# A recommendation tower on one core: transposes placed later, one table in plain fp32, b2 by a float32r product, subtractions spread out

## The chip, the cores and the metric

One core of a Trainium2 chip. The metric is the device time of one execution in microseconds, lower is better. Profiles are of one execution, and their times start with the span.

## What is computed

For 512 samples there are 26 embedding tables of 128 columns (1000 to 125000 rows) and a dense feature vector of 128. Everything is fp32.

```python
e = stack([tbl_s[ids[:, s]] for s in range(26)], axis=1)       # 512 x 26 x 128
combined = concatenate([dense[:, None, :], e], axis=1)          # 27 vectors for each sample
inter = einsum('bfd,bgd->bfg', combined, combined)              # all products of two of them
z = concatenate([dense, inter[:, iu, ju], dense], axis=1)       # upper triangle, without the diagonal
h = maximum(z @ W_top1 + b_top1, 0)                             # 512 wide
h = maximum(h @ W_top2 + b_top2, 0)                             # 256 wide
y = h @ W_top3
```

## The kernel before

The batch is four tiles of 128 samples. All 27 vectors of a sample must stand as columns in the tile `et` (128 partitions = the vector's 128 elements). They come there in two ways.

**One-hot tables.** Twelve small tables (`ONEHOT`, padded to 1024 rows) are read whole, and the look-up is a matrix product with a one-hot matrix. A table is eight chunks of 128 rows, so there are 96 chunks, `("oh", 0)` to `("oh", 95)`. For a chunk VectorE compares the ids with the row numbers and writes a 128x512 tile `onehot` (L560), in a ring of eight (`OH_SLOTS`): chunk x waits until TensorE is done with chunk x - 8. So that float32r products lose nothing, each table is split in two halves of 512 columns, `("split", h)`: ScalarE rounds raw to `tab_hi` (L500), VectorE subtracts it from raw into `tab_lo` (L547), and TensorE makes two float32r products per chunk into one PSUM bank (L403, L405). After a table's eighth chunk, ScalarE or VectorE (`ONEHOT_BY`) copies the bank to `et` (L506, L590), `("copy", i)`. Two banks alternate. `chunk` already has a branch for tables in `PLAIN` (one fp32 product straight from raw), which no table takes.

**Gathered tables.** Fourteen tables are read by indirect DMA, 56 gathers of 128 rows in all, issued one by one by GpSimd (L371). They fall into 16 groups, four for a tile (4, 4, 3 and 3 tables): groups 0 to 3 are tile 0. There are ten buffers (`GATHER_SLOTS`). `("group", g)` on TensorE waits for all gathers of the group and for the copy of group g - 1, since all groups use PSUM bank 4, and transposes 3 or 4 blocks (L415). ScalarE or VectorE (`GROUP_BY`) copies them to `et` (L515, L594).

**Products and layers.** `("gram", n, piece)` multiplies each sample's 27 columns with themselves, tile n in eight pieces; tile 0 takes two samples at a time (L435), the others one (L439). It waits for all one-hot copies and for the tile's four groups. `evac` copies a quarter of the samples (four copies, L525 or L604, by `EVAC_BY`) to `g_sb`, then `select` on VectorE overwrites parts by a mask (three instructions, L614). `("mlp1", t, c)` is the first layer in four blocks for a tile, five fp32 products each (L456), and needs all selects of the tile; ScalarE's `relu` follows (L534). `bias2` puts b2 into PSUM by a product of the identity with b2 spread over all partitions (L465, fp32), `mlp2` adds four products (L473), and VectorE finishes with w3 (L619).

**Order.** Nothing is scheduled at run time. `PE_ORDER`, `ACT_ORDER` and `DVE_ORDER` are the orders of the work on TensorE, ScalarE and VectorE, written out by hand; semaphores join them. TensorE first makes 30 transposes of the identity (`warm`). The loads (ids, tables, weights, b2 last of all) go through SyncE's queue, where the ids of table i wait for the one-hots of table i - 4, and a table waits for the split of the table five before it.

Of the kernel before, what the change touches and what calls it, by code (L numbers as in the profile page):

```python
# [4 lines left out]
P = 128  # L5
# [13 lines left out]
PLAIN = []  # L19
# [7 lines left out]
OH_SLOTS = 8  # L27
IDS_SLOTS = 4
# [25 lines left out]
SPG = 4  # L54
# [8 lines left out]

PIECE = 4
# [10 lines left out]
def slot_pairs(z):  # L75
# [10 lines left out]
EVAC_BY = ["AAAV", "AAAA", "VAVA", "VAAA"]  # L86

GROUP_BY = "AAAAAAAAAAVAVAAV"
ONEHOT_BY = "AAAAAAAAAAAV"
# [26 lines left out]
    ("zeros",), ("split", 0), ("split", 1), ("split", 2), ("split", 3), ("split", 4), ("split", 5), ("copy", 0),  # L116
# [35 lines left out]
def build(nc, dense_t, ids, ids_t, tables, oh_tables, w1g, w1d, b1_t, w2, b2, w3, out):  # L152
# [4 lines left out]
    with ctx:  # L157
# [68 lines left out]
        def bank(b):  # L226
            return acc[:, b * 512:(b + 1) * 512]
# [57 lines left out]
        def h2_bank():  # L285
            return bank(5)
# [392 lines left out]
```

## Time and profile before

| | us |
|---|---|
| median of three timed runs | 119.74 |
| lowest, highest | 118.23, 121.43 |
| profiled execution, its own time | 116.58 |
| its span, from the first to the last instruction | 114.8 |
| busy: TensorE, VectorE, GpSimd, ScalarE | 100.1, 81.2, 69.1, 61.7 |

The profiled execution is shorter than each of the timed ones. Sums are made against its span; 1.8 us of its time lie outside. TensorE ("PE") reports an fp32 product as two records, a transpose and a float32r product as one. The records of matmuls overlap, so the price of one is the distance from start to start. "issue" is time in which an engine waited for nothing that the profile shows.

### The profile page before, as it was taken

How to read it: one execution, taken by the hardware profiler on the slowest of the kernel's cores; microseconds unless marked ns; L12 is line 12 of the kernel's file. 1: busy time of each engine (PE TensorE's matmuls, PEld its weight loads, DVE VectorE, ACT ScalarE, POOL GpSimd, SP SyncE). 2: the span in 40 equal slices, each digit the busy share in tenths (PEclk: the TensorE clock that was granted, in tenths of full speed). 3: DMA queues.
4: the chain of work that ended last, by engine and by line, in shares of the span. 5: the costliest groups of instructions: out<-in, count | busy, mean ns of one | idle time of the engine just before them, and what ended most of it. 6: DMA issues, size and time to landing. Idle time of an engine off the chain costs nothing.

```text
span 114.8 us, 3369 instructions
## 1 busy us (share of the span) xinstructions
PE 100.1 (87%) x1374; PEld 85.1 (74%) x1374; DVE 81.2 (71%) x206; ACT 61.7 (54%) x116; POOL 69.1 (60%) x64
## 2 busy tenths in 40 slices
PE   4946999967069999999999989769999999999991
PEld 4935888753057888886888779569988998987990
DVE  4399999999806999999999614868701896098001
ACT  7944697858022795886356031978632840293220
POOL 3778788887777777778788777777774000000000
PEclk9999999999967999999999999999999999999999
DMA  1699997976867189799211121232122000000000
GB/s 47 214 392 388 398 339 201 316 286 118 318 216 267 59 286 282 236 336 222 69 30 46 26 70 47 51 71 53 47 64 56 9 0 6 0 6 6 0 0 1
DMA packets 7135, 16.00 MB, mean 139 GB/s; under 512 B 1872, under 2 KB 2128, under 8 KB 7120
## 3 DMA queue, kind: packets, MB, share of 16 engines
q1 hardware_dynamic: 5328, 12.12, 31.2%
q0 software_dynamic: 1792, 3.67, 11.4%
q8 instruction: 11, 0.18, 0.7%
q14 instruction: 4, 0.03, 0.1%
HBM read 15.78 MB, written 0.00 MB: 138 GB/s over the span
## 4 chain that ended last, share of the span: by engine, by line
PE 41%; POOL 31%; issue 10%; DMA 7%; ACT 5%; DVE 3%; DVEq 0%
POOL gathered L371 31%; PE acc L456 15%; DMA gathered<-in_tbl,ids_i 5%; PE acc L439 5%; ACT g_sb L525 5%; PE acc L405 5%; PE acc L403 5%; PE acc L473 5%; PE acc L435 4%; PE acc L415 3%; DVE g_sb L614 2%; DMA ids_i<-in_ids 2%; DVE et L590 1%; PE acc L465 1%; DVE acc L619 0%
## 5 line engine op out<-in xcount | busy, mean ns | idle before, releaser
L371 POOL DMA_INDIRECT gathered<-in_tbl,ids_i x56 | 68.1, 1215 | 18.1 <-issue 16.8
L560 DVE TENSOR_SCALAR onehot<-ids_bc,rowid 128x512 fp32r<-128x512 int32 x96 | 40.3, 485 | 5.2 <-PE acc L405 3.4
L403 PE MATMUL acc<-onehot,tab_hi 128*128 128x512 f32 x96 | 39.4, 411 | 3.0 <-DVE tab_lo L547 2.6
L405 PE MATMUL acc<-onehot,tab_lo 128*128 128x512 f32 x96 | 38.3, 399 | 0.0
L403 PEld LDWEIGHTS acc<-onehot,tab_hi 128*128 128x128 f32 x96 | 18.6, 194 | 7.4 <-DVE tab_lo L547 2.9
L405 PEld LDWEIGHTS acc<-onehot,tab_lo 128*128 128x128 f32 x96 | 18.6, 194 | 3.6
L515 ACT ACTIVATE et<-acc 128x512 f32<-128x512 f32 (+1 forms) x13 | 13.4, 1028 | 10.5 <-PE acc L415 10.4
L525 ACT ACTIVATE g_sb<-acc 27x128 f32<-27x128 f32 x48 | 12.9, 268 | 9.4 <-PE acc L435 4.4
L506 ACT ACTIVATE et<-acc 128x512 f32<-128x512 f32 x11 | 12.6, 1142 | 9.7 <-PE acc L405 9.7
L500 ACT ACTIVATE tab_hi<-raw 128x512 fp32r<-128x512 f32 x24 | 14.7, 641 | 5.5 <-DMA raw<-in_oh_tables 3.7
L456 PE MATMUL acc<-g_sb,w_sb 128*128 128x128 f32 x128 | 16.9, 275 | 0.0
L547 DVE TENSOR_TENSOR tab_lo<-raw,tab_hi 128x512 fp32r<-128x512 f32 x24 | 15.6, 683 | 1.0 <-ACT tab_hi L500 0.9
L614 DVE COPY_PREDICATED g_sb<-in_ring,acc 27x128 f32<-27x128 int32 x48 | 14.2, 296 | 2.6 <-ACT g_sb L525 1.6
L456 PEld LDWEIGHTS acc<-g_sb,w_sb 128*128 128x128 f32 x128 | 15.6, 192 | 0.0
L415 PE MATMUL acc<-ident,gathered 128*128 128x128 f32 x56 | 9.2, 283 | 5.3 <-DMA gathered<-in_tbl,ids_i 5.3
L534 ACT ACTIVATE h1t_sb<-acc,b_sb 128x128 f32<-128x128 f32 x16 | 5.7, 365 | 13.0 <-PE acc L456 12.9
L415 PEld LDWEIGHTS acc<-ident,gathered 128*128 128x128 f32 x56 | 6.7, 143 | 7.6 <-issue 6.5
L439 PE MATMUL acc<-et 128*32 128x27 f32 x768 | 9.8, 195 | 0.9 <-issue 0.7
L439 PEld LDWEIGHTS acc<-et 128*32 128x32 f32 x768 | 8.3, 110 | 3.0 <-issue 2.0
L619 DVE SCALAR_TENSOR_TENSOR acc<-acc,w_bc 128x256 f32<-128x256 f32 x4 | 1.7, 432 | 12.1 <-PE acc L473 12.1
L604 DVE COPY g_sb<-acc 27x128 f32<-27x128 f32 x16 | 4.6, 286 | 4.7 <-PE acc L439 3.8
L473 PE MATMUL acc<-w_sb,h1t_sb 128*128 128x256 f32 x32 | 7.7, 382 | 0.0
(28 smaller groups left out, 54.3 us busy)
## 6 DMA issues: line engine op xcount, KB each, us to landing
raw<-in_oh_tables SPq DMA_DIRECT2D x12, 512.0 KB, 5.5
ids_bc<-in_ids_t SPq DMA_DIRECT2D x12, 256.0 KB, 4.4
w_sb<-in_w1g SPq DMA_DIRECT2D x4, 256.0 KB, 5.5
gathered<-in_tbl,ids_i POOLq DMA_INDIRECT x56, 4.2
w_sb<-in_w SPq DMA_DIRECT2D x1, 512.0 KB, 6.0
dense<-in_dense_t SPq DMA_DIRECT2D x1, 256.0 KB, 6.0
w_sb<-in_w1d SPq DMA_DIRECT2D x1, 256.0 KB, 4.7
raw<-in_w1d SPq DMA_DIRECT2D x1, 256.0 KB, 4.9
```

The source lines that it names most:

```text
L371: pool.indirect_dma_start(out=gathered[:, g % GATHER_SLOTS, a * DIM:(a + 1) * DIM], out_offset=None, in_=tables[s], in_offset=bass.Indirec ...
L403: nc.tensor.matmul(oh_bank(i), tab_hi[:, h % TAB_SLOTS, cc * DIM:(cc + 1) * DIM], rows, start=(c == 0), stop=False)
L405: last = nc.tensor.matmul(oh_bank(i), tab_lo[:, h % TAB_SLOTS, cc * DIM:(cc + 1) * DIM], rows, start=False, stop=(c == CHUNKS - 1))
L415: last = nc.tensor.transpose(bank(4)[:, a * P:(a + 1) * P], gathered[:, g % GATHER_SLOTS, a * DIM:(a + 1) * DIM], ident[:, :])
L439: last = nc.tensor.matmul(gram_dst(n, s, j), e, e[:, 0:F], start=True, stop=True)
L456: last = nc.tensor.matmul(h1_bank(c), w1_sb[:, k, c * P:(c + 1) * P], x, start=(n == 0), stop=(n == KT))
L473: last = nc.tensor.matmul(h2_ps, h1t_sb[:, t % 2, c, :], w2_sb[:, c, :], start=False, stop=(c == BLOCKS - 1))
L500: nc.scalar.activation(tab_hi[:, h % TAB_SLOTS, :], raw[:, raw_slot(i), half * HALF:(half + 1) * HALF], ACT.Copy)\
L525: last = nc.scalar.activation(g_block(n, s, q), gram_block(n, s, SPAN + KT * q), ACT.Copy)
L547: nc.vector.tensor_tensor(tab_lo[:, h % TAB_SLOTS, :], raw[:, raw_slot(i), half * HALF:(half + 1) * HALF], f32(tab_hi[:, h % TAB_SLOTS, :] ...
L560: nc.vector.tensor_scalar(onehot[:, x % OH_SLOTS, :], ids_bc[:, i % IDS_SLOTS, :], rowid[:, c:c + 1], None, ALU.is_equal).then_inc(onehot_ ...
L614: last = nc.vector.copy_predicated(g_block(n, s, q), mask, gram_block(n, s, KT * q))
```

## The change

- `PLAIN = [0]`: the first one-hot table (eight chunks) has no splits. TensorE multiplies raw with the one-hots in fp32. 22 splits remain, renumbered, so `("split", 0)` is now of the second table. The raw buffer of table 0 is free when its eight chunks are done.
- `PE_ORDER`: groups 0 to 9 stood behind chunks 8, 19, 26, 33, 44, 55, 63, 71, 83 and 95. Groups 0 to 5 now stand behind chunks 18, 31, 39, 56, 60 and 69, group 6 behind chunk 95, groups 7 to 9 among the pieces of gram 0. The later ones and the layers are shuffled a little.
- `DVE_ORDER`: splits stand alone, in pairs, and once three of them with one one-hot between; before, runs of four, three and two. VectorE copies table 10 and groups 5, 7, 10, 12, 14 and 15 (before: table 11 and groups 10, 12 and 15).
- b2: `bias2` is gone. `mlp2` starts with a float32r product of `b2_rows` (ones in rows 0 and 64, else zero, filled by VectorE at the start) with `b2_split` (upper half b2 rounded by ScalarE, lower half the rest, subtracted by VectorE).
- `y_terms`: VectorE's last step writes its products to SBUF rather than to PSUM.
- `HALVED = 0`, so the new halves of a table (`half_chunk`) are not used. `GRAM_AFTER` states the same waits of gram on selects as before.

```diff
-PLAIN = []
+PLAIN = [0]
+HALVED = 0
+GRAM_AFTER = [None, None, 0, 1]
-EVAC_BY = ["AAAV", "AAAA", "VAVA", "VAAA"]
-GROUP_BY = "AAAAAAAAAAVAVAAV"
-ONEHOT_BY = "AAAAAAAAAAAV"
+EVAC_BY = ["AAAV", "AVVA", "AAAA", "AVAA"]
+GROUP_BY = "AAAAAVAVAAVAVAVV"
+ONEHOT_BY = "AAAAAAAAAAVA"
 PE_ORDER = [
     ("warm", 30), ("oh", 0), ("oh", 1), ("oh", 2), ("oh", 3), ("oh", 4), ("oh", 5), ("oh", 6), ("oh", 7), ("oh", 8),
-    ("group", 0), ("oh", 9), ("oh", 10), ("oh", 11), ("oh", 12), ("oh", 13), ("oh", 14), ("oh", 15), ("oh", 16),
-    ("oh", 17), ("oh", 18), ("oh", 19), ("group", 1), ("oh", 20), ("oh", 21), ("oh", 22), ("oh", 23), ("oh", 24),
...
+    ("oh", 93), ("oh", 94), ("oh", 95), ("group", 6), ("gram", 0, 0), ("gram", 0, 1), ("group", 7), ("gram", 0, 2),
+    ("gram", 0, 3), ("group", 8), ("gram", 0, 4), ("gram", 0, 5), ("gram", 0, 6), ("group", 9), ("gram", 0, 7),
+    ("gram", 1, 0), ("gram", 1, 1), ("group", 10), ("gram", 1, 2), ("gram", 1, 3), ("gram", 1, 4), ("gram", 1, 5),
+    ("group", 11), ("gram", 1, 6), ("gram", 1, 7), ("mlp1", 0, 0), ("mlp1", 0, 1), ("group", 12), ("gram", 2, 0),
+    ("gram", 2, 1), ("mlp1", 0, 2), ("mlp1", 0, 3), ("gram", 2, 2), ("gram", 2, 3), ("mlp2", 0), ("group", 13),
+    ("mlp1", 1, 0), ("gram", 2, 4), ("gram", 2, 5), ("gram", 2, 6), ("group", 14), ("gram", 2, 7), ("mlp1", 1, 1),
+    ("mlp1", 1, 2), ("group", 15), ("mlp1", 1, 3), ("gram", 3, 0), ("gram", 3, 1), ("gram", 3, 2), ("gram", 3, 3),
+    ("mlp2", 1), ("mlp1", 2, 0), ("gram", 3, 4), ("gram", 3, 5), ("gram", 3, 6), ("mlp1", 2, 1), ("gram", 3, 7),
+    ("mlp1", 2, 2), ("mlp1", 2, 3), ("mlp2", 2), ("mlp1", 3, 0), ("mlp1", 3, 1), ("mlp1", 3, 2), ("mlp1", 3, 3),
+    ("mlp2", 3),
 ]
 ACT_ORDER = [
...
+    ("split", 18), ("group", 4), ("copy", 7), ("split", 19), ("split", 20), ("split", 21), ("copy", 8), ("b2_hi",),
+    ("copy", 9), ("copy", 11), ("group", 6), ("group", 8), ("group", 9), ("evac", 0, 0), ("evac", 0, 1),
...
 DVE_ORDER = [
-    ("ring",), ("oh", 0), ("oh", 1), ("oh", 2), ("oh", 3), ("oh", 4), ("oh", 5), ("oh", 6), ("oh", 7), ("split", 0),
-    ("split", 1), ("split", 2), ("split", 3), ("oh", 8), ("oh", 9), ("oh", 10), ("split", 4), ("split", 5),
...
+    ("ring",), ("b2_rows",), ("oh", 0), ("oh", 1), ("oh", 2), ("oh", 3), ("oh", 4), ("oh", 5), ("oh", 6), ("oh", 7),
+    ("oh", 8), ("oh", 9), ("oh", 10), ("split", 0), ("split", 1), ("oh", 11), ("oh", 12), ("oh", 13), ("split", 2),
...
+    ("oh", 90), ("oh", 91), ("oh", 92), ("copy", 10), ("oh", 93), ("oh", 94), ("oh", 95), ("dense_sum",),
+    ("group", 5), ("b2_lo",), ("group", 7), ("evac", 0, 3), ("select", 0, 0), ("group", 10), ("select", 0, 1),
...
-            def bias2(t):
-                if t == 0:
-                    pe.wait_ge(small_in, 48)
-                else:
-                    pe.wait_ge(y_ready, t)
-                nc.tensor.matmul(h2_bank()[:, 0:H2], ident[:, :], b2_bc[:, :], start=True, stop=False)
-
             def mlp2(t):
                 if t == 0:
                     pe.wait_ge(w2_in, 16)
-                h2_ps = h2_bank()[:, 0:H2]
+                    pe.wait_ge(b2_rows_ready, 3)
+                    pe.wait_ge(b2_lo_ready, 1)
+                else:
+                    pe.wait_ge(y_ready, t)
+
+                nc.tensor.matmul(h2_bank(), b2_rows[:, :], b2_split[:, :], start=True, stop=False)
+                h2_ps = h2_bank()
+            def b2_hi():
+                act.wait_ge(small_in, 48)
+                nc.scalar.activation(b2_split[:, :], b2_bc[:, :], ACT.Copy).then_inc(b2_hi_ready, 1)
+            def b2_rows_set():
+
+                nc.vector.memset(f32(b2_rows[:, :]), 0.0).then_inc(b2_rows_ready, 1)
+                dve.wait_ge(b2_rows_ready, 1)
+                nc.vector.memset(f32(b2_rows[0:1, :]), 1.0).then_inc(b2_rows_ready, 1)
+                nc.vector.memset(f32(b2_rows[P // 2:P // 2 + 1, :]), 1.0).then_inc(b2_rows_ready, 1)
+
+            def b2_lo():
+                dve.wait_ge(b2_hi_ready, 1)
+                nc.vector.tensor_tensor(b2_split[P // 2:P, :], b2_bc[P // 2:P, :], f32(b2_split[P // 2:P, :]),
+                                        ALU.subtract).then_inc(b2_lo_ready, 1)
```

## Rows read from the trace of the kernel before

**Rows 1.** The page's first part: busy time, share of the span, instructions.
```profile
PE 100.1 (87%) x1374; PEld 85.1 (74%) x1374; DVE 81.2 (71%) x206; ACT 61.7 (54%) x116; POOL 69.1 (60%) x64
```
**Rows 2.** Timeline of TensorE: start, us, instructions, idle time before and its releaser.
```profile
9.53 0.50 PE L403 MATMUL acc<-onehot,tab_hi 128*128 128x512 f32 x1 [2.64 <-DVE tab_lo L547]
...
23.97 0.52 PE L415 MATMUL acc<-ident,gathered 128*128 128x128 f32 x3 [0.93 <-DMA gathered<-in_tbl,ids_i]
...
32.49 0.79 PE L415 MATMUL acc<-ident,gathered 128*128 128x128 f32 x3 [4.19 <-DMA gathered<-in_tbl,ids_i]
```
**Rows 3.** Stretch after the longest wait: length, busy times, granted clock, DMA.
```profile
32.50:35.90 3.40, 3.40 (x10) 2.82 (x11) 0.83 (x2) 1.48 (x2) 2.76 (x3) 0.51 0.85 318
```
**Rows 4.** Timeline of VectorE in the one-hot phase and at its end.
```profile
5.62 3.25 DVE L560 TENSOR_SCALAR onehot<-ids_bc,rowid 128x512 fp32r<-128x512 int32 x8 [1.76 <-DMA ids_bc<-in_ids_t]
...
20.71 2.48 DVE L547 TENSOR_TENSOR tab_lo<-raw,tab_hi 128x512 fp32r<-128x512 f32 x4
...
34.18 0.69 DVE L560 TENSOR_SCALAR onehot<-ids_bc,rowid 128x512 fp32r<-128x512 int32 x1 [3.03 <-PE acc L405]
...
47.86 1.89 DVE L547 TENSOR_TENSOR tab_lo<-raw,tab_hi 128x512 fp32r<-128x512 f32 x3
...
52.83 1.29 DVE L547 TENSOR_TENSOR tab_lo<-raw,tab_hi 128x512 fp32r<-128x512 f32 x2
...
65.41 1.03 DVE L590 COPY et<-acc 128x512 f32<-128x512 f32 x1 [0.96 <-PE acc L405]
```
**Rows 5.** Chain that ended last, float32r products of 512 columns: one of 48.
```profile
56.03 0.23 PE acc L405
```
**Rows 6.** Timeline of GpSimd: gathers, one instruction each; the last two rows enclose 18.
```profile
8.51 2.39 POOL L371 DMA_INDIRECT gathered<-in_tbl,ids_i  x1 [0.30 <-issue]
...
12.55 1.39 POOL L371 DMA_INDIRECT gathered<-in_tbl,ids_i  x1 [0.30 <-issue]
...
20.42 3.69 POOL L371 DMA_INDIRECT gathered<-in_tbl,ids_i  x1 [0.30 <-issue]
...
27.80 1.28 POOL L371 DMA_INDIRECT gathered<-in_tbl,ids_i  x1 [0.30 <-issue]
...
31.18 0.94 POOL L371 DMA_INDIRECT gathered<-in_tbl,ids_i  x1 [0.30 <-issue]
...
48.37 0.99 POOL L371 DMA_INDIRECT gathered<-in_tbl,ids_i  x1 [0.30 <-issue]
...
52.55 2.48 POOL L371 DMA_INDIRECT gathered<-in_tbl,ids_i  x1 [0.30 <-issue]
...
65.58 0.94 POOL L371 DMA_INDIRECT gathered<-in_tbl,ids_i  x1 [0.30 <-issue]
...
86.80 0.94 POOL L371 DMA_INDIRECT gathered<-in_tbl,ids_i  x1 [0.30 <-issue]
```
**Rows 7.** The tile gathered from 62 to 90 us.
```profile
DMA to landing us min/median/max: 2.4/2.6/3.5
```
**Rows 8.** Timeline of ScalarE: the first casts, waiting for the first table.
```profile
6.96 1.15 ACT L500 ACTIVATE tab_hi<-raw 128x512 fp32r<-128x512 f32 x2 [1.22 <-DMA raw<-in_oh_tables]
```
**Rows 9.** Chain that ended last, its end: start, us, what, records.
```profile
105.52 4.73 PE acc L456 x40
110.25 0.43 PE acc L465 x2
```
**Rows 10.** Timeline of TensorE: five wide gram pieces, and five narrow ones.
```profile
66.69 2.54 PE L435 MATMUL acc<-et 128*64 128x54 f32 x80 [0.45 <-DVE et L590]
...
98.76 1.67 PE L439 MATMUL acc<-et 128*32 128x27 f32 x160
```
**Rows 11.** The page's costliest groups: busy, mean ns, idle before.
```profile
L525 ACT ACTIVATE g_sb<-acc 27x128 f32<-27x128 f32 x48 | 12.9, 268 | 9.4 <-PE acc L435 4.4
L614 DVE COPY_PREDICATED g_sb<-in_ring,acc 27x128 f32<-27x128 int32 x48 | 14.2, 296 | 2.6 <-ACT g_sb L525 1.6
```
**Rows 12.** The tile of b2 spread over the partitions: its load.
```profile
DMA to landing us min/median/max: 6.9/6.9/6.9
```

More of the change, by code:

```diff
@@ L27 @@
 OH_SLOTS = 8
+HALVED = 0
+COPIES = [(i, None) for i in range(NOH - HALVED)] + [(i, h) for h in range(2 if HALVED else 0)
+                                                     for i in range(NOH - HALVED, NOH)]
+COPIES_DONE = [len(COPIES) - (HALVED if t < TILES // 2 else 0) for t in range(TILES)]
 IDS_SLOTS = 4
@@ L126 @@
-    ("relu", 3, 0), ("relu", 3, 1), ("relu", 3, 2), ("relu", 3, 3),
+    ("zeros",), ("split", 0), ("split", 1), ("split", 2), ("split", 3), ("copy", 0), ("split", 4), ("split", 5),
+    ("split", 6), ("split", 7), ("copy", 1), ("group", 0), ("split", 8), ("split", 9), ("copy", 2), ("split", 10),
+    ("dense",), ("split", 11), ("copy", 3), ("group", 1), ("split", 12), ("split", 13), ("copy", 4), ("group", 2),
+    ("split", 14), ("copy", 5), ("split", 15), ("split", 16), ("split", 17), ("copy", 6), ("group", 3),
@@ L127 @@
+    ("relu", 2, 2), ("relu", 2, 3), ("evac", 3, 3), ("relu", 3, 0), ("relu", 3, 1), ("relu", 3, 2), ("relu", 3, 3),
 ]
 DVE_ORDER = [
[L130 to L131 removed]
[12 rows of a table removed]
[L144 to L145 removed]
@@ L149 @@
+    ("select", 1, 1), ("select", 1, 2), ("select", 1, 3), ("mlp2", 0), ("group", 14), ("select", 2, 0),
+    ("select", 2, 1), ("group", 15), ("select", 2, 2), ("select", 2, 3), ("mlp2", 1), ("evac", 3, 1),
+    ("select", 3, 0), ("select", 3, 1), ("select", 3, 2), ("select", 3, 3), ("mlp2", 2), ("mlp2", 3),
 ]
@@ L227, in bank, with half_cols, half_bank @@
             return acc[:, b * 512:(b + 1) * 512]
+        def half_cols(half):
+            return slice(0, OH_COLS) if half is None else slice(half * OH_COLS // 2, (half + 1) * OH_COLS // 2)
+        def half_bank(i, half):
+            return oh_bank(i) if half is None else bank((6, 2)[half] + i % 2)[:, 0:OH_COLS // 2]
         def oh_bank(i):
@@ L285, in h2_bank @@
         def h2_bank():
-            return bank(5)
+            return bank(5)[:, 0:H2]
         PIECES = list(range(NOH))
@@ L407, in chunk, with half_chunk @@
                 last.then_inc(chunk_done, 1)
+            def half_chunk(x, half):
+                i, c = divmod(x, CHUNKS)
+                if c == 0 and half == 0:
+                    for e, count in copied_by(ONEHOT_BY, i - 1):
+                        pe.wait_ge(oh_copied[e], count)
+                cols = slice(half * OH_COLS // 2, (half + 1) * OH_COLS // 2)
+                rows = onehot[:, x % OH_SLOTS, cols]
+                h = SPLITS.index((i, 2 * c // CHUNKS))
+                pe.wait_ge(tab_lo_ready, h + 1)
+                pe.wait_ge(onehot_ready, x + 1)
+                cc = c % (CHUNKS // 2)
+                nc.tensor.matmul(half_bank(i, half), tab_hi[:, h % TAB_SLOTS, cc * DIM:(cc + 1) * DIM], rows,
+                                 start=(c == 0), stop=False)
+                last = nc.tensor.matmul(half_bank(i, half), tab_lo[:, h % TAB_SLOTS, cc * DIM:(cc + 1) * DIM], rows,
+                                        start=False, stop=(c == CHUNKS - 1))
+                if c == CHUNKS - 1:
+                    last.then_inc(half_done, 1)
             def group(g):
@@ L475, in mlp2 @@
                 last.then_inc(h2_ready, 1)
-            steps = {"warm": warm, "oh": chunk, "group": group, "gram": gram, "mlp1": mlp1, "bias2": bias2,
+            steps = {"warm": warm, "oh": chunk, "half": half_chunk, "group": group, "gram": gram, "mlp1": mlp1,
                      "mlp2": mlp2}
@@ L623, in _ @@
             steps = {"split": split, "oh": onehots, "copy": copy_onehot, "dense_sum": dense_sum,
-                     "group": group, "evac": evac, "select": select, "ring": ring, "mlp2": mlp2}
+                     "group": group, "evac": evac, "select": select, "ring": ring, "mlp2": mlp2,
+                     "b2_rows": b2_rows_set, "b2_lo": b2_lo}
             for kind, *at in DVE_ORDER:
```

69 lines of the change are left out of this document (32 added, 37 removed), and 42 rows, old and new, of tables (DVE_ORDER, PE_ORDER).

## The prediction

> **What bounds the kernel now.** I read the page's busy times first. TensorE is busy 87% of the span [rows 1], so each microsecond in which it neither works nor runs at full clock is a candidate, and so is each microsecond of work added to it. Next the timeline of TensorE, looking only at rows with an idle time in front. In the one-hot phase (9.5 to 65.2 us) it waits 2.64 us for the first split table, 0.93 us for the gathers of group 2 and 4.19 us for those of group 3 [rows 2]. During the long wait nothing is multiplied, and after it the granted clock is 0.51 of full speed for 3.4 us [rows 3]: half of 3.4 is another 1.7 us.
>
> Then VectorE's timeline. Without waits it paces the phase: 8 one-hots take 3.25 us (0.405 each), 4 subtractions 2.48 us (0.62 each) [rows 4]. That is 8 x 0.405 + 2 x 0.62 = 4.48 us per table, against 16 products at 0.23 us = 3.7 us on TensorE [rows 5]. VectorE can run at most eight one-hots ahead, so TensorE's wait for group 3 comes back as an idle 3.03 us of VectorE [rows 4].
>
> Last GpSimd's timeline. Its 56 gathers follow one another with 0.30 us between them, and none waits for a transpose. Once the one-hots are over, 18 gathers leave one every 1.25 us, from 65.58 to 86.80 [rows 6], and land 2.4 to 3.5 us (median 2.6) after issue [rows 7]. This is a fixed supply: group 11 is complete at about 71.8, group 12 at 76.8, group 14 at 85.6, group 15 at 89.3. Before, TensorE comes to group 15 at about 93.2, so the supply has some 4 us in hand there. A tail that starts earlier meets it.
>
> **The change, part by part.**
>
> *First table in plain fp32 (PLAIN).* Its splits go: 2 x 0.62 us off VectorE, and two casts off ScalarE, which has room. TensorE need only wait for the raw table, landed at 6.96 [rows 8], not for cast and subtraction: it starts at about 7.0 instead of 9.53. The price of an fp32 product of 512 columns does not stand in the trace. An fp32 product of 256 columns is two records, 0.43 us [rows 9]; one of 128 columns is two of the 40 in 4.73 us, 0.24 us [rows 9]. Columns set it, so I take 0.86 us; below, 0.46 (as cheap as the split pair [rows 5]), above, 4 x 0.24 = 0.96. Eight cost 6.9 us, so table 0 ends at 13.9 (10.7 to 14.7) against 9.53 + 3.7 = 13.2. Standing alone it is a loss of 0.7 us on TensorE; it pays because VectorE is the pacer. Raw slot 0 comes free at 13.9 instead of 10, so the sixth table's load starts 4 us later; the slot's next user on TensorE comes after 28, which hides it.
>
> *Transposes later.* Group 3 moves from behind chunk 33 to behind chunk 56, group 2 from 26 to 39. TensorE reaches group 2 at about 29 and group 3 at about 38.5, where before they were complete at 23.9 and 32.4 [rows 2]. The 0.93, the 4.19 and the half clock go. With them goes VectorE's 3.03.
>
> *The one-hot phase by VectorE.* It starts at 5.62, as before, since the three small fills for the b2 rows fit into the 1.76 us it waits for ids [rows 4]. Then 96 x 0.405 = 38.9, 22 x 0.62 = 13.6, the copy of table 10 that it now makes in between 1.03 (as the copy at 65.41 [rows 4]), and 0.3 for short waits while TensorE chews on table 0: 59.5 us. TensorE's own sum is 7.0 + 6.9 + 88 x 0.456 + 22 transposes at 0.11 = 56.4, so VectorE decides. The last chunk ends at 60.0, not 65.2.
>
> *What now queues at the seam.* Group 6 follows on TensorE. It shares one PSUM bank with group 5, whose copy VectorE makes behind the last one-hot and the sum of w1 (two inputs of 512 columns, as a subtraction 0.62 [rows 4]): 59.5 + 0.62 + 1.03 = 61.2. TensorE idles 1.2 us, transposes 3, and gram 0 starts at 61.7 against 66.69 [rows 10]. Gain at this point: 5.0 us. Another new wait: ScalarE's cast of b2 stands before the copies of tables 9 and 11 and needs b2, the last small load, which took 6.9 us to land [rows 12]. It is issued some 3 us (six loads) behind the last ids load, and that waits for the 64th one-hot: 5.62 + 0.3 + 64 x 0.405 + 19 x 0.62 = 43.6, so b2 is in at about 53.5. Copy 9 must be done for chunk 88 at 55.6, and is at about 55.0. If the load is 2 us later, 1.0 us of the phase is lost, but the tail waits for gathers anyway.
>
> *The tail.* A wide gram piece is 0.51 us (five in 2.54 [rows 10]); a narrow one 0.33 (five in 1.67 [rows 10]) to 0.5, I use 0.38, and the same in both kernels; an mlp1 block 4.73 / 4 = 1.18 at the end and 1.12 in the middle; an mlp2 four products of 256 columns, 1.73 [rows 9]; a ScalarE evacuation of one sample row 4 x 0.268 = 1.1, a select 3 x 0.296 = 0.93 [rows 11]. Walking PE's new list: groups 6 to 9 and gram 0 until 67.1; group 10 waits to 68.2 (1.1 us after two gram 1 pieces take most of it: idle 0.3); gram 1 pieces to 69.9; group 11 waits to 71.8 (idle 1.9); two pieces; mlp1 of tile 0 waits for its last select, 73.4, since group 10's copy now stands among the selects; two blocks to 75.7; group 12 waits to 76.8 (idle 1.1). Then 12.2 us of work (gram 2 in part, six mlp1 blocks and one mlp2, groups 13 and 14, with 0.4 us of waiting for group 14) bring it to group 15 at about 89.1, complete at 89.3. Behind it: one mlp1 block, gram 3, mlp2 1, four blocks, mlp2 2, to 102.2; the evacuations and selects of gram 3 (5.1 us from its last matmul at 100.43 to 105.52 before [rows 9, 10], now with ScalarE taking three rows and VectorE one, 98.3 to 103.4) hold mlp1 of tile 3 until 103.5. Before it started at 105.52 [rows 9]. Gain at this point: 2.0 us; 3.0 of the 5.0 were given back to the gathers.
>
> *b2 by float32r.* The product was two records, 0.43 us [rows 9]; a float32r one of 256 columns is not in the trace; half of the 512-column record is 0.11, the upper bound is 0.43. Only the last of four lies on the ending chain: gain 0.3 (0 to 0.4). Sum with the gathers unmoved: 114.8 - 2.0 - 0.3 = 112.5.
>
> *At most two subtractions in a row.* This acts on the supply. A gather takes 0.94 us with VectorE quiet (31.18) and 1.28 beside one-hots (27.80). Beside four subtractions in a row it took 3.69; beside three 0.99; beside two 1.39 and 2.48 [rows 4, 6]. So runs of four cost 2.4 us over the 1.28, pairs 0.1 or 1.2. Before has two runs of four (the other, beside the gather at 8.51, cost 1.1 over), one of three (-0.3), two pairs (0.1, 1.2): 4.5 in all. The new list has seven runs of two or three: 7 x 0.1 to 7 x 1.2, so the supply moves between 3.8 earlier and 3.9 later. The quick gathers during VectorE's stall are lost (four at +0.33), and as many microseconds come back since one-hots end 4.3 us sooner: zero. I take 0.8 earlier, a little to the side of the rows with fewer long runs. Up to about 1 us of that arrives at the end, because the select chain (73.4 above) and the final chain stop it: best 111.0.
>
> VectorE's subtraction reads two SBUF tensors. The Trainium skill, page "SBUF — State Buffer", section "Who interferes with whom", says that such an instruction contends only with GpSimd reads and infers that descriptor generation, needing the write side, is left alone, while one-input operations in a two-port mode do block it. The 0.99 us beside three subtractions and the 1.28 beside one-hots agree; the 3.69 beside four speaks against it [rows 6]. By that rule the cap brings nothing and the sum stays at 112.5.
>
> **Total.** Span 111.8 by my value, 3.0 us less. The profiled execution took 116.58 for its span of 114.8; the median of the three timed runs is 119.74, 3.2 us more. I carry the difference over: 119.74 - 3.0 = 116.7, and put the forecast at 116.5 because part of the extra may be longer group 3 waits, which go.
>
> **Rivals.**
> 1. *The cap brings nothing or the supply slips by up to 2 us.* For it: pairs that cost 1.2, the rule above, and VectorE busy without pause in 31 to 36. Span 112.5 to 114.5, time 117.4 to 119.4: within 2%.
> 2. *The supply is 1.5 us or more earlier, and the timed runs lose their excess too.* Span 111.0, time 114.0 to 115.9. For it: 3.69 and 2.48 us gathers are few and long.
> 3. *Slower: a wait in the tail long enough to cost the clock.* Groups 11 and 12 already keep TensorE idle 1.9 and 1.1 us. If the supply slips 3.9, the full price of seven pairs, one wait passes 4 us, like the 4.19 of before, and 3.4 us at 0.51 clock follow [rows 2, 3], 1.7 more: 112.5 + 3.9 + 1.7 = 118.1, time 123.0. It decides from a slip of about 3.2. Against it: that every pair be as bad as the worst.
> 4. *The change doesn't do what it says:* fp32 products cost the upper bound and the copy 9 wait bites, so the phase ends no earlier than 63; the tail's own waits swallow that. Span 113.5 to 115, within 2%.
>
> **How the numbers follow.** Forecast 0.45 (own range 115.9 to 117.3), rival 1 0.25, rival 2 0.15, rival 3 0.08, rival 4 0.07. Faster by over 2% (below 117.3; 2% is about what a measurement of this kernel can tell): forecast and rival 2, 0.60. Within 2%: rivals 1 and 4 and a slip that stops short of rival 3, 0.31. Slower: 0.09. The range runs from rival 2's bottom, 114.0, to rival 1's top, 119.4, and leaves out rival 3 and part of 4.
>
> **What would show it.** Right: first one-hot matmul near 7.0 and table 0 in about 6.9 us; no gather wait of TensorE before group 10; full clock from 28 to 60; VectorE's last one-hot near 59.5; gram 0 near 61.7; new waits at groups 11 and 12 in the tail; last gather issued between 85 and 87; mlp1 of tile 3 from about 102.7. Wrong: gathers longer than 1.5 us beside pairs of subtractions and a last issue after 88; a 512-column fp32 product over 1 us; a clock under 1.00 in the tail.

## The result and the profile after

The changed kernel took 122.37 us (median of 4 executions, 121.15 to 123.1) against 118.98 us for the kernel before (4 executions): ratio 1.034, 95% interval 1.018 to 1.051. By the medians the ratio is 1.028. It was forecast at 116.5 us. Medians here and below are over all executions of a set; a ratio with an interval goes by the fast ones alone, those within 1.5% of their kernel's fastest.

First the page of the changed kernel: busy time, then the granted clock in slices of 3.03 us each (9 is 90% of full speed or more, 5 is half), then the chain that ended last.

```profile
span 121.3 us, 3364 instructions
PE 107.0 (88%) x1370; PEld 87.5 (72%) x1370; DVE 82.3 (68%) x211; ACT 58.5 (48%) x112; POOL 77.6 (64%) x64
PEclk9999999999999999999999555556999999999999
POOL gathered L392 53%; PE acc L496 11%; DMA gathered<-in_tbl,ids_i 5%; PE acc L479 4%; PE acc L512 4%; ACT g_sb L568 2%; PE acc L455 2%; DMA ids_i<-in_ids 2%; DVE g_sb L665 1%; PE acc L508 1%; DVE y_terms L682 0%; ACT h1t_sb L581 0%; DVEq L165 0%
```

The third line answers to [rows 3]: the fall of the clock has moved from the one-hot phase into the tail and is longer. In the last line, the gathers (L392, before L371) make up 53% of the chain. GpSimd is busy for 8.5 us more, with the same 56 gathers. Its timeline shows where, and answers to [rows 6]:

```profile
26.52 3.07 POOL L392 DMA_INDIRECT gathered<-in_tbl,ids_i  x1 [0.30 <-issue]
...
31.89 3.67 POOL L392 DMA_INDIRECT gathered<-in_tbl,ids_i  x1 [0.30 <-issue]
...
42.74 5.14 POOL L392 DMA_INDIRECT gathered<-in_tbl,ids_i  x1 [0.30 <-issue]
48.19 1.60 POOL L392 DMA_INDIRECT gathered<-in_tbl,ids_i  x1 [0.30 <-issue]
50.10 6.33 POOL L392 DMA_INDIRECT gathered<-in_tbl,ids_i  x1 [0.30 <-issue]
...
95.25 0.94 POOL L392 DMA_INDIRECT gathered<-in_tbl,ids_i  x1 [0.30 <-issue]
```

And VectorE over the same time, in answer to [rows 4]:

```profile
42.53 5.24 DVE L607 TENSOR_SCALAR onehot<-ids_bc,rowid 128x512 fp32r<-128x512 int32 x13
47.68 1.29 DVE L594 TENSOR_TENSOR tab_lo<-raw,tab_hi 128x512 fp32r<-128x512 f32 x2
48.89 0.48 DVE L607 TENSOR_SCALAR onehot<-ids_bc,rowid 128x512 fp32r<-128x512 int32 x1
49.28 0.69 DVE L594 TENSOR_TENSOR tab_lo<-raw,tab_hi 128x512 fp32r<-128x512 f32 x1
49.89 6.42 DVE L607 TENSOR_SCALAR onehot<-ids_bc,rowid 128x512 fp32r<-128x512 int32 x16
56.23 1.11 DVE L641 COPY et<-acc 128x512 f32<-128x512 f32 x1
```

The gather of 5.14 us ends at 47.88, 0.20 us after the subtraction at 47.68 has begun; that of 6.33 ends at 56.43, 0.20 after the copy at 56.23. Each lasted as long as the run of one-hots beside it, 13 and 16 of them. In the tail TensorE then waits for the late gathers, and its clock falls. It is idle for 3.44 us before group 8. Up to 66 us, well into this wait, the granted clock is 1.00; from 68 to 82 us it is 0.50, which is 1.2 of 2.4 GHz. The second row below takes in both levels, hence its mean of 0.66. Its columns are length, busy times of TensorE, its weight loads, VectorE, ScalarE and GpSimd, granted clock, DMA share and GB/s.

```profile
67.96 1.09 PE L455 MATMUL acc<-ident,gathered 128*128 128x128 f32 x4 [3.44 <-DMA gathered<-in_tbl,ids_i]
```
```profile
61.40:78.50 17.10, 10.82 (x261) 9.12 (x261) 3.78 (x9) 5.38 (x15) 13.01 (x14) 0.66 0.22 55
```

The one-hot phase itself came out as worked out ahead. TensorE starts on table 0 at 7.04, and the 16 records end where the next begin, at 13.61 (0.82 us a product). No gather makes it wait before 62 us. The end of the chain:

```profile
112.40 4.73 PE acc L496 x40
117.13 0.12 PE acc L508
117.26 1.74 PE acc L512 x8
```

Against [rows 9], the two records of b2 (0.43 us) are one of 0.12, and all stands 6.9 us later.

### The profile page after: what moved, and what is told of

Its sections match the earlier page's. It is cut to its first block, busy times and chain, and to the rows that moved or that the text cites. A ratio compares the mean times of both kernels' runs of the same rounds, so it can differ in the third digit from the quotient of the medians.

```text
span 121.3 us, 3364 instructions
## 1 busy us (share of the span) xinstructions
PE 107.0 (88%) x1370; PEld 87.5 (72%) x1370; DVE 82.3 (68%) x211; ACT 58.5 (48%) x112; POOL 77.6 (64%) x64
## 3 DMA queue, kind: packets, MB, share of 16 engines
q0 software_dynamic: 1792, 3.67, 10.8%
## 4 chain that ended last, share of the span: by engine, by line
POOL 53%; PE 23%; issue 12%; DMA 6%; ACT 3%; DVE 1%; DVEq 0%
POOL gathered L392 53%; PE acc L496 11%; DMA gathered<-in_tbl,ids_i 5%; PE acc L479 4%; PE acc L512 4%; ACT g_sb L568 2%; PE acc L455 2%; DMA ids_i<-in_ids 2%; DVE g_sb L665 1%; PE acc L508 1%; DVE y_terms L682 0%; ACT h1t_sb L581 0%; DVEq L165 0%
## 5 line engine op out<-in xcount | busy, mean ns | idle before, releaser
L392 POOL DMA_INDIRECT gathered<-in_tbl,ids_i x56 | 76.6, 1367 | 18.1 <-issue 16.4
L424 PE MATMUL acc<-onehot,tab_hi 128*128 128x512 f32 x88 | 35.7, 406 | 1.2 <-DVE onehot L607 1.1
L426 PE MATMUL acc<-onehot,tab_lo 128*128 128x512 f32 x88 | 34.5, 392 | 0.0
L424 PEld LDWEIGHTS acc<-onehot,tab_hi 128*128 128x128 f32 x88 | 16.5, 188 | 7.1 <-DVE tab_lo L594 3.0
L539 ACT ACTIVATE tab_hi<-raw 128x512 fp32r<-128x512 f32 x22 | 13.6, 638 | 12.3 <-PE acc L426 7.2
L558 ACT ACTIVATE et<-acc 128x512 f32<-128x512 f32 (+1 forms) x10 | 10.3, 1028 | 17.7 <-PE acc L455 17.6
L426 PEld LDWEIGHTS acc<-onehot,tab_lo 128*128 128x128 f32 x88 | 16.5, 188 | 3.0 <-issue 0.2
L455 PE MATMUL acc<-ident,gathered 128*128 128x128 f32 x56 | 10.7, 315 | 8.0 <-DMA gathered<-in_tbl,ids_i 7.4
L645 DVE COPY et<-acc 128x384 f32<-128x384 f32 (+1 forms) x6 | 5.5, 915 | 6.8 <-PE acc L455 6.7
L682 DVE SCALAR_TENSOR_TENSOR y_terms<-acc,w_bc 128x256 f32<-128x256 f32 x4 | 1.7, 425 | 9.8 <-PE acc L512 9.8
```

Source lines behind the costliest of these rows:

```text
L392: pool.indirect_dma_start(out=gathered[:, g % GATHER_SLOTS, a * DIM:(a + 1) * DIM], out_offset=None, in_=tables[s], in_offset=bass.Indirec ...
L424: nc.tensor.matmul(oh_bank(i), tab_hi[:, h % TAB_SLOTS, cc * DIM:(cc + 1) * DIM], rows, start=(c == 0), stop=False)
L426: last = nc.tensor.matmul(oh_bank(i), tab_lo[:, h % TAB_SLOTS, cc * DIM:(cc + 1) * DIM], rows, start=False, stop=(c == CHUNKS - 1))
L455: last = nc.tensor.transpose(bank(4)[:, a * P:(a + 1) * P], gathered[:, g % GATHER_SLOTS, a * DIM:(a + 1) * DIM], ident[:, :])
L539: nc.scalar.activation(tab_hi[:, h % TAB_SLOTS, :], raw[:, raw_slot(i), half * HALF:(half + 1) * HALF], ACT.Copy)\
```

## Experiments

Theory 1: a gather started beside one-hots may be held, that is, not end until VectorE runs something that is not a one-hot, so long runs cost long gathers. An instruction put into such a run to end it is called an opening below. Rivals: table loads come closer together and slow the gathers (A); the subtractions hold them (B); one part of the change alone, above all the fp32 table, makes the loss (C).

"Last issue" below is the start of the 56th gather in the profiled execution. It was 86.80 before and 95.25 after.

**An opening behind every fourth one-hot (a_gap4).**

```diff
+            def pause(k):
+                nc.vector.tensor_tensor(pause_sb[:, k * CHUNKS:(k + 1) * CHUNKS], rowid[:, :], rowid[:, :], ALU.subtract)
 DVE_ORDER = [ ...
-    ("oh", 63), ("oh", 64), ("oh", 65), ("oh", 66), ("oh", 67), ...
+    ("oh", 63), ("oh", 64), ("oh", 65), ("oh", 66), ("pause", 6), ("oh", 67), ...
```

> The changed kernel with one more tiny instruction on VectorE (a 128x8 subtraction of two SBUF tensors into a scratch tile, 14 of them) behind every fourth one-hot of an unbroken run, so that no run is longer than four. Theory 1 (a gather that falls badly is held until VectorE runs something other than a one-hot, so the runs of 13 and 16 one-hots cost 5.1 and 6.3 us gathers): no gather over about 2.3 us, the last gather is issued near 87 rather than 95.3, span about 112 to 114, ratio to before about 0.97 to 0.99. Rival A (the gathers are late because the table loads now come closer together in the DMA queues): the gathers between 26 and 57 us stay as long as 3 to 6 us, last issue 94 to 96, span 120 to 122. Both expect the one-hot phase some 1 us longer.

115.03 us (4 executions, 114.08 to 115.74), before 118.5 in the same set. Last issue 87.87, span 113.9, clock 1.00 nearly throughout. Rival A expected a last issue of 94 to 96 with the loads as they were. This is one profile and one set of four, though, and what the changed kernel does by itself comes out further below. Gathers of this kernel, and VectorE beside the longest:

```profile
48.80 2.07 POOL L395 DMA_INDIRECT gathered<-in_tbl,ids_i  x1 [0.30 <-issue]
51.17 1.58 POOL L395 DMA_INDIRECT gathered<-in_tbl,ids_i  x1 [0.30 <-issue]
53.06 3.02 POOL L395 DMA_INDIRECT gathered<-in_tbl,ids_i  x1 [0.31 <-issue]
```
```profile
52.63 1.66 DVE L610 TENSOR_SCALAR onehot<-ids_bc,rowid 128x512 fp32r<-128x512 int32 x4
54.21 0.15 DVE L614 TENSOR_TENSOR pause_sb<-rowid 128x8 f32<-128x8 f32 x1
54.29 1.67 DVE L610 TENSOR_SCALAR onehot<-ids_bc,rowid 128x512 fp32r<-128x512 int32 x4
55.88 0.15 DVE L614 TENSOR_TENSOR pause_sb<-rowid 128x8 f32<-128x8 f32 x1
```

"No gather over 2.3 us" was missed: the gather at 53.06 went past the opening at 54.21 and ended just behind that at 55.88. So a held gather can pass one opening; it did not pass the second.

**Subtractions spread evenly, nothing added (a_even).** One subtraction in front of every fourth one-hot.

> The changed kernel with VectorE's subtractions spread evenly, one in front of every fourth one-hot (nothing added, 22 subtractions as before), so that runs of one-hots are four long except the first. Theory 1 (gathers are held until something other than a one-hot runs): no gather over about 2.3 us, last issue near 88 to 90, span about 113 to 115. Rival A (table loads): last issue 94 to 96, span 120 to 122. Rival B (it is the subtractions, two in SBUF inputs, that hold gathers): the sum of subtraction time is the same, so the last issue stays about 95.

119.31 us (118.67 to 119.8), before 118.5. Last issue 90.81: none of the three expectations. No gather is held past 2.7 us, but from 14.46 to 38.52 twelve in a row take 1.88. The first two, and VectorE beside them:

```profile
14.46 1.88 POOL L392 DMA_INDIRECT gathered<-in_tbl,ids_i  x1 [0.30 <-issue]
16.65 1.88 POOL L392 DMA_INDIRECT gathered<-in_tbl,ids_i  x1 [0.31 <-issue]
```
```profile
14.75 0.68 DVE L594 TENSOR_TENSOR tab_lo<-raw,tab_hi 128x512 fp32r<-128x512 f32 x1
15.35 1.66 DVE L607 TENSOR_SCALAR onehot<-ids_bc,rowid 128x512 fp32r<-128x512 int32 x4
16.94 0.68 DVE L594 TENSOR_TENSOR tab_lo<-raw,tab_hi 128x512 fp32r<-128x512 f32 x1
```

They start every 2.19 us, which is 4 x 0.396 + 0.605, the time from start to start of four one-hots and a subtraction: each meets the same pattern again. And 1.88 is 1.28 + 0.605, a gather beside one-hots plus the whole subtraction. In these rows the gather begins in the last one-hot before a subtraction and gets no further while that runs. The same sum gives two gathers of the kernel before [rows 6]: 1.28 + 4 x 0.605 = 3.70 for the 3.69, 1.28 + 2 x 0.605 = 2.49 for the 2.48. A group of four tables is then late in the one-hot phase too: TensorE waits 4.22 us for its gathers at 49.80.

**One part alone, and all but one part (b_plain, a_noplain).**

```diff
-PLAIN = []
+PLAIN = [0]
```

in the kernel before, its two splits taken out of the orders; and the reverse in the changed kernel.

> The kernel before with one part of the change: the first table in plain fp32 (its splits left out, the others renumbered), all orders otherwise as before. Theory 1 (gathers suffer where VectorE never pauses): TensorE still waits for group 3 here, so VectorE pauses, but it has runs of 13 and 12 one-hots; a moderate loss at most, last gather issue 86 to 91, span 113 to 118. Rival C (the fp32 table alone makes the loss, through TensorE or the later raw slot): span 119 or more.

115.96 us (6 executions, 115.25 to 118.11), last issue 88.43. One gather here does not follow theory 1. It begins in the fourth of 13 unbroken one-hots and ends at 37.38, 0.20 us into the thirteenth, so a hold can also end inside a run:

```profile
33.72 3.66 POOL L370 DMA_INDIRECT gathered<-in_tbl,ids_i  x1 [0.30 <-issue]
```
```profile
32.41 5.23 DVE L559 TENSOR_SCALAR onehot<-ids_bc,rowid 128x512 fp32r<-128x512 int32 x13
37.56 0.68 DVE L546 TENSOR_TENSOR tab_lo<-raw,tab_hi 128x512 fp32r<-128x512 f32 x1
```

> The changed kernel without one part: the first table is split again like the others (PLAIN empty, its two splits put in front), transposes late, b2 and all else as changed. Theory 1: VectorE still runs without a pause from about 15 to 60 us, so gathers are still held in the runs of 13 and 16, last issue 93 to 97, span 119 to 123. Rival C (the fp32 table makes the loss): last issue near 88, span 113 to 116.

116.9 us (116.26 to 118.21), last issue 85.10, before 118.5 in both. Neither set shows the loss, which speaks against rival C as far as sets of six and four executions can. But what theory 1 expected of the second failed too: with VectorE as busy, and with the same runs of 13 and 16, no gather was over 2.1 us.

**Openings in the two longest runs alone; a single one (a_long, a_shift).** Six tiny subtractions in the runs of 13 and 16, or one in front of one-hot 20.

> The changed kernel with the tiny subtraction only inside the runs of 13 and 16 one-hots (behind every fourth, six in all). Theory 1 (a held gather waits for the end of the run): nothing changes before 46 us, the gathers of 5.1 and 6.3 us become at most 2.3, last issue near 95.3 - 7 = 88 to 90, span 113 to 116, ratio to before 0.96 to 0.99. If these two are not the seat of the loss, the last issue stays over 92.

> The changed kernel with one single tiny subtraction on VectorE, in front of one-hot 20; all runs stay as long as they were. Theory 1 with run length alone: last issue stays 94 to 97, span 120 to 122. Theory 1 with phase (whether a gather is held depends on where in a one-hot of 0.396 us it starts; 4 x 0.396 = 1.58 is also the distance of two unheld gathers, so a phase once taken repeats itself): a shift of a tenth of a microsecond is enough to move every later gather to another place, so the last issue can come out anywhere from 84 to 97 and the long gathers stand at other places than 42.7 and 50.1.

a_long: 117.32 us (114.95 to 119.0), before 117.84; last issue 89.71, in place of 5.14 and 6.33 us gathers of 3.0 at most (2.3 were expected). a_shift: 120.3 us, 115.94 to 122.27 for one and the same program; last issue 93.21 with gathers of 5.14 and 7.03 us in the long runs, the same places. The one opening left the two longest holds in their places, and run length decided how long they were; two shorter ones went (1.88 and 1.69 us in place of 3.07 and 3.67). But the scatter asked for another question: is it the program that holds gathers, or the execution?

**More openings; openings without the change (a_gap2, b_gap4).** The same edit, behind every second one-hot, and in the kernel before.

> As a_gap4, but the tiny subtraction behind every second one-hot of a run. Theory 1: gathers at most about 1.6 us, but VectorE, which paces the one-hot phase, gets some 20 more instructions of about 0.1 us: gram 0 starts 1.5 to 2 us later than in a_gap4 (61.99), last issue 84 to 87, span 112 to 115, within 1% of a_gap4. If gathers are not better than with every fourth, the opening is not what they wait for.

> The kernel before with the tiny subtraction behind every fourth one-hot of a run (13 of them), nothing of the change. Theory 1: its gathers of 2.4 to 3.7 us beside runs go, group 3 comes earlier, the 4.2 us wait and the half clock of TensorE shrink or vanish; the timed runs scatter less (before: 115.4 to 122.9) and lie at 114 to 117, ratio 0.96 to 0.99. If holds depend on the change alone, nothing moves: ratio 1.00.

a_gap2: 115.78 us (115.49 to 116.95), last issue 86.26, span 113.8; its longest gather takes 2.47 us, not 1.6 as expected. b_gap4: 117.76 us, before 117.84, ratio 1.004 (0.973 to 1.034), though its last issue came at 85.14. The 4.19 us wait for gathers is gone (1.24 and 1.63 us in its place), yet the kernel before gains nothing from it, against what was expected. In its tail TensorE waits for no gather: span minus last issue is 30.5 us there and 26.0 in a_gap4. Its scatter (115.94 to 121.16) did not shrink either. So what scatters the kernel before isn't shown: these four executions speak against holds, and the kernel itself has one profile alone, from a short execution.

**The changed kernel again (after_again), the openings again, and every third (a_gap4_again, a_gap3).**

> The changed kernel itself once more, to see how far one and the same program scatters. If gathers are held by the phase in which they meet VectorE's one-hots, and that phase is drawn anew in each execution (loads land a little earlier or later), single runs spread over several us, mostly above the kernel before: 116 to 123, median 120 to 122.5. If the holds belong firmly to this program, all runs lie within 1.5 us around 122.4.

116.99 us median, 112.0 to 120.74 in 12 executions, where 120 to 122.5 was expected; before 117.38 in the same set (22 executions, 114.95 to 123.31). The medians are level, 0.997. The ratio with an interval, 0.980 (0.973 to 0.987), rests on few executions of this program (112.0 and 113.17). So the program that had lost 3% now loses nothing. The profiled execution is the fastest of all:

```profile
47.16 2.39 POOL L392 DMA_INDIRECT gathered<-in_tbl,ids_i  x1 [0.30 <-issue]
49.85 1.19 POOL L392 DMA_INDIRECT gathered<-in_tbl,ids_i  x1 [0.30 <-issue]
51.34 1.28 POOL L392 DMA_INDIRECT gathered<-in_tbl,ids_i  x1 [0.30 <-issue]
52.93 1.28 POOL L392 DMA_INDIRECT gathered<-in_tbl,ids_i  x1 [0.30 <-issue]
54.51 1.28 POOL L392 DMA_INDIRECT gathered<-in_tbl,ids_i  x1 [0.30 <-issue]
```
```profile
49.65 6.42 DVE L607 TENSOR_SCALAR onehot<-ids_bc,rowid 128x512 fp32r<-128x512 int32 x16
```

The same run of 16 one-hots, again 0.20 us old when a gather starts: 1.19 us here, 6.33 in the first profile. The stretches (same columns as before) of the first execution and of this one:

```profile
26.50:57.90 31.40, 30.22 (x135) 23.15 (x134) 31.40 (x71) 16.61 (x22) 28.48 (x10) 1.00 0.62 190
```
```profile
26.30:57.30 31.00, 29.78 (x133) 22.90 (x132) 31.00 (x70) 16.59 (x22) 25.56 (x18) 1.00 0.66 210
```

VectorE is busy without a gap in both; GpSimd gets 10 gathers done in the one and 18 in the other. The DMA share is the higher (0.66 against 0.62, 210 against 190 GB/s) where the gathers are short, the opposite of what rival A needs; and the long holds end with VectorE's runs. Rival A falls. Last issue was 83.91, span 110.2: 11.3 us earlier and 11.1 us shorter than in the first profile.

> The changed kernel with the tiny subtraction behind every fourth one-hot once more, for an interval: median 114.5 to 116, spread under 2.5 us, ratio to before 0.965 to 0.985, ratio to the changed kernel about 0.95. A hold can last four one-hots at most, so it should scatter least.

115.88 us (12 executions, 113.91 to 118.31), ratio to before 0.992 (0.984 to 1.000). The spread is 4.4 us where under 2.5 was expected, and the ratio is less good. In its profile the last issue is at 90.15, with two gathers of 3.02 us: a hold can last past an opening more than once in an execution.

> Between a_gap4 and a_gap2: the tiny subtraction behind every third one-hot of a run. Last issue 85 to 88, span 112 to 114, median 114 to 116. Worth having if it beats every fourth by over 0.5 us; the tail is bound by 16 gathers at 1.25 us and the work behind them, so not much is left.

115.39 us (6 executions, 114.24 to 116.53), last issue 87.35, ratio 0.988 (0.978 to 0.997).

**One-hots by a two-input instruction (a_twoin).**

```diff
-                nc.vector.tensor_scalar(onehot[:, x % OH_SLOTS, :], ids_bc[:, i % IDS_SLOTS, :],
-                                        rowid[:, c:c + 1], None, ALU.is_equal).then_inc(onehot_ready, 1)
+                v = rowid[:, c:c + 1]
+                rows = bass.AP(v.tensor, v.offset, [v.ap[0], [0, OH_COLS]])
+                nc.vector.tensor_tensor(onehot[:, x % OH_SLOTS, :], ids_bc[:, i % IDS_SLOTS, :], rows,
+                                        ALU.is_equal).then_inc(onehot_ready, 1)
```

> The changed kernel with each one-hot made by an instruction of two SBUF inputs (ids and the row number spread over 512 columns) rather than one input and a scalar per partition. It should take about 0.60 us like a subtraction rather than 0.396, so the one-hot phase is 19 us longer and the kernel slower, 125 to 135 us. What is asked is the gathers: if it is the one-input one-hot that holds them, every gather is 0.94 to 1.1 us and the last is issued at 2.9 + 55 x 1.25 to 1.35 = 72 to 77. If any busy VectorE holds them, they stay at 1.3 us and more with long ones among them.

134.38 us, one execution. The gathers of this kernel, by their tile (shortest, median and longest in ns, first and last start), and its one-hots on the page:

```profile
L392 POOL DMA_INDIRECT gathered<-in_tbl,ids_i x56: 941/947/1102, 2.9 to 71.9; - x56
```
```profile
L609 DVE TENSOR_TENSOR onehot<-ids_bc,rowid 128x512 fp32r<-128x512 int32 x96 | 61.0, 699 | 1.1 <-DMA ids_bc<-in_ids_t 1.1
```

VectorE is busier than ever (104 us), yet no gather takes over 1.10 us and the last is issued at 71.91. So a gather is slowed or held only where one-input one-hots run; a busy VectorE or subtractions by themselves do neither. Rival B falls for the holds of 5.14 and 6.33 us, beside which no subtraction ran. It does not fall altogether: a gather that begins in the last one-input one-hot before a subtraction takes its 0.605 us more (a_even). On the loads this run says little, as its one-hot phase is some 20 us longer and spreads them out. Nor does it separate the number of inputs from the speed of the instruction (0.396 us against about 0.60), as both changed together.

**The changed kernel on another chip, and gathers tied to one-hots (after_third, a_gate).** For a_gate, each gather from 3 to 33 waits in addition for a count of finished one-hots.

```diff
+                    if n < len(GATHER_AFTER) and GATHER_AFTER[n] > 0:
+                        pool.wait_ge(onehot_ready, GATHER_AFTER[n])
```

> The changed kernel a third time. If the time is drawn anew in each execution, the runs scatter over 112 to 121 again with a median of 116 to 119. If there is something that holds for a whole launch (the first four executions were all at 121.2 to 123.1, none of the next twelve was over 120.8), the runs of this launch sit closely together somewhere between 112 and 123.

121.54 us (6 executions, 118.7 to 124.05), before 119.87: neither a median of 116 to 119 nor runs that sit closely together. Last issue 92.91.

> The changed kernel with each of the gathers 3 to 33 waiting in addition for a count of finished one-hots (the counts at which the same gathers started in the execution with a span of 110.2 us), so that a gather can only start at a fixed place within a one-hot. Theory 1 (the phase decides whether a gather is held): the lottery ends. Either the place is good, gathers in runs take 1.2 to 1.3 us, last issue 84 to 86, times 112 to 115 with a scatter under 1.5 us; or it is bad and the runs of 13 and 16 hold a gather every time, times over 120, with the same small scatter. If the scatter stays at 8 us, it isn't the phase at the start of a gather.

121.04 us (12 executions, 118.93 to 125.11), last issue 92.74, a hold of 6.33 us again. Inconclusive: only 13 of the 31 waits were waited for at all, so the place in a one-hot was not fixed, and the scatter of 6 us speaks neither for nor against a phase. The kernels of this set ran on another chip than those of the experiments before, and all lay higher. In after_third a gather of 3.68 us is one of the two outcomes of a situation that exists elsewhere too. Gather and VectorE in after_third, then in a_noplain:

```profile
32.11 3.68 POOL L392 DMA_INDIRECT gathered<-in_tbl,ids_i  x1 [0.30 <-issue]
```
```profile
31.60 1.29 DVE L594 TENSOR_TENSOR tab_lo<-raw,tab_hi 128x512 fp32r<-128x512 f32 x2
32.80 2.86 DVE L607 TENSOR_SCALAR onehot<-ids_bc,rowid 128x512 fp32r<-128x512 int32 x7
```
```profile
34.08 1.69 POOL L392 DMA_INDIRECT gathered<-in_tbl,ids_i  x1 [0.30 <-issue]
```
```profile
33.57 1.28 DVE L594 TENSOR_TENSOR tab_lo<-raw,tab_hi 128x512 fp32r<-128x512 f32 x2
34.77 2.46 DVE L607 TENSOR_SCALAR onehot<-ids_bc,rowid 128x512 fp32r<-128x512 int32 x6
```

Both start 0.51 us behind the first of two subtractions that one-hots follow. The one ends 0.2 us into the third one-hot, the other only when the next subtraction has begun. In after_again, the same program as after_third, this gather took 1.69 us as well. At a hundredth of a microsecond the trace doesn't show what decides.

**Side by side once more (after_fourth, a_gap4_third, a_gap3_again).**

> The changed kernel beside the two below and the kernel before on one chip. Its median was 122.4 (before 119.0), 117.0 (before 117.4) and 121.5 us (before 119.9) in the three sets so far. If each chip or set has its own share of held gathers, it comes out between 116 and 123 again, and the two kernels with bounded runs must not follow it.

118.27 us (6 executions, 115.84 to 122.17), before 119.12 (11 executions), ratio 0.998 (0.986 to 1.010). The profiled execution took 122.17; its last issue is at 94.27, with gathers of 5.15 and 6.34 us in the two long runs.

> The changed kernel with a tiny subtraction behind every fourth one-hot of a run, a third time. Theory 1 (a hold lasts until VectorE runs something else, whether it happens is a draw): 114.5 to 117 us wherever it runs, at least 1.5 us below before; where the changed kernel is at 121 or more, 5 us below it.

116.46 us (113.5 to 119.94): once a whole execution at 119.94, so openings behind every fourth do not exclude a bad one.

> The same behind every third one-hot: 114 to 116.5 us, no more than 0.5 us from every fourth, scatter under 3 us. If it is over 118 where the changed kernel is slow, run length does not bound the loss.

115.78 us (115.07 to 116.57), last issue 87.42, ratio 0.991 (0.982 to 0.999). The kernels with bounded runs didn't follow the changed one. The changed kernel's 28 executions reach from 112.0 to 124.05 us, with a median of 119.26; the 68 of the kernel before have a median of 119.09. So the change as a whole moved the middle of the distribution by nothing that can be told, and widened it. The executions with an opening behind every third one-hot, 12 in two sets, lie from 114.24 to 116.57, and no gather in their two profiles takes over 2.35 us. This is the version to keep: by median it is 2.0 and 3.3 us below the kernel before and 1.6 and 2.5 below the changed kernel, at the cost of the changed kernel's best executions. The ratios with an interval put its gain on the kernel before at about 1%, the medians at 1.7% and 2.8%.

## Why the prediction was wrong

- *TensorE's start and the fp32 table: right.* 7.04 for 7.0, and 0.82 us a product for 0.86 (0.46 to 0.96). As one part alone it came to 115.96 in its one set.
- *No gather wait in the one-hot phase, VectorE as the pacer: right.* The last one-hot ends at 58.4 (59.5 forecast), gram 0 starts at 60.7 (61.7), 6.0 us sooner than before.
- *The tail is fed by the gathers: right.* In every profile of the changed kernel and of its versions with openings, span minus last issue is 26.0 to 26.3 us (27.5 in a_gap2, whose gram 0 starts 3.3 us later); the walk gave 112.5 - 86.8 = 25.7. b2 by float32r: 0.12 us for 0.11. One slip without weight: a select, 3 x 0.296, is 0.89 us and not 0.93.
- *The supply: here it failed.* The step reads: "the supply moves between 3.8 earlier and 3.9 later", with 0.8 earlier taken, and "the quick gathers during VectorE's stall are lost (four at +0.33), and as many microseconds come back ...: zero". It came 8.45 us later: 95.25 - 86.80, with 26.0 behind it the 121.3 us measured. The sum had a price for subtractions and none for a run of one-hots. Holds to the end of such a run, 5.14 us beside 13 and 6.33 beside 16, are the term that was put at nothing. The quantity to look at was the length of VectorE's runs of one-hots, and that they would now run without a stall.
- *The price of subtractions was misread too.* I set it by the length of a run of them. The rows go by where the gather begins. In the last one-hot before them it pays 0.605 us for each subtraction (3.69 = 1.28 + 4 x 0.605), and a_even shows the same for single ones, which the sum had as free. A gather that begins inside a pair or a run of three pays little (1.39 and 0.99). By this reading breaking up runs of four wins nothing by itself, and spreading the subtractions out evenly gave 119.31 us against 118.5.
- *The Trainium skill, "SBUF — State Buffer", section "Who interferes with whom".* The prediction used its half on two-input instructions, which infers that they leave descriptor generation alone. The median of 0.947 us beside two-input one-hots agrees; the 0.605 that a subtraction adds among one-input one-hots does not follow from it. The other half of the section says that a VectorE instruction in a two-port mode, which a one-input operation can enter, and GpSimd lock each other out of the shared ports for the whole instruction. It is the half that speaks against this change, and 1.28 and up to 6.33 us beside one-input one-hots agree with it in kind. In length they go beyond it: a gather was held over 13 and over 16 instructions.
- *Rival 3: right in kind, its number by luck.* A late supply, a long wait (3.44 us) and a lower clock all came. It was priced at 123.0 us, close to the 122.37 measured, and given 0.08. Its slip was 3.9 and the measured one 8.45; the two holds alone last 8.9 us more than two gathers of 1.28. Its span was 118.1 and the measured one 121.3; what made up for this were the 4.9 us that it carried over from span to time, where the profiled execution had 1.8. And its 1.7 us for the clock cost nothing that shows: span minus last issue is 26.0 with the clock at 0.50 for a good part of the tail, and 26.3 in the execution at 1.00 throughout, as the tail waits for gathers either way.
- *The scatter was left out.* The kernel before already spread over 118.2 to 121.4 with a profile at 116.6, and I read the difference as something that would go. By medians the changed kernel came to 1.028, 0.997, 1.014 and 0.993 of the kernel before in four sets. One set of four decided the comparison with the forecast; that of after_again, at 116.99, would have lain within 0.5 us of it. Neither says by itself what the change does. The supply is not one number: the last issue of this program was at 95.25, 83.91, 92.91 and 94.27 in its four profiles. The forecast mechanism at its best is the execution with a span of 110.2 (111.8 forecast). What decides in an execution whether gathers are held, and whether the chip has a part in it, isn't settled.

## What to carry to other kernels

Where GpSimd issues indirect gathers, look at what VectorE runs beside them: not how busy it is, but how long its unbroken runs of instructions like these one-hots are (one SBUF input, 128x512, 0.396 us each; others were not tried). Before removing the stalls that had been giving the gathers room, break the runs every third instruction or so by something tiny of another kind. Moving full subtractions there did not do it (a_even). And where single executions of one program differ by several per cent, repeat the set before explaining a difference of three.

## What the runs showed of the hardware

- A gather takes 0.94 us with VectorE quiet (1.10 at most on two-input instructions), 1.28 in a run of one-input one-hots (1.19 if it starts in the run's first), or is held, mostly until the run ends: 5.14 us beside 13, 6.33 beside 16. These ended 0.20 us after the start of the next subtraction or copy; one of 7.03 us in a_shift, beside 16 as well, ended only 0.91 us into the copy, and one of 3.66 us in b_plain ended inside its run of 13, 0.20 us into the last of them.
- Either outcome occurs in the same program at the same place, 0.20 us into the same run.
- 1.28 + 0.30 us between gathers is four one-hots (4 x 0.396), so the next gather starts at the same point of a one-hot. Where it starts in the last one-hot before a subtraction (a_even) twelve in a row took 1.88: the subtraction's 0.605 us is added whole.
- A 128x8 subtraction adds 0.08 us to VectorE's path (54.21 to 54.29). With one behind every fourth one-hot the longest gather of three profiles took 3.02 us, behind every third 2.35.
